# A state-space stage with transposes, splits and stores in another order, three ScalarE functions in halves, and extra products ahead of two TensorE sections

**Profiler page.** One profiled execution on the slowest core, in us unless ns is written; L12 is line 12 of the kernel. 1 busy time (PEld: TensorE's weight loads), 2 busy tenths in 40 slices (PEclk: granted clock), 3 DMA queues, 4 the chain that ended last, 5 costly groups with the idle time before them and its releaser, 6 DMA issues. The chain is left out here.

```text
span 3062.1 us, 33207 instructions
## 1 busy us (share of the span) xinstructions
PE 2443.4 (80%) x9976; PEld 1161.8 (38%) x9976; DVE 1902.4 (62%) x3089; ACT 1252.1 (41%) x2028; POOL 1384.4 (45%) x795
## 2 busy tenths in 40 slices
PE   5899999996489999955777778787786546999993
PEld 3334444433245555532222223232222123555552
DVE  3888888885432232223888889888888954322224
ACT  1455555553322222224656555564555422222220
POOL 2112222212235555404657575665767632555551
PEclk7899999998689999967889989898998776999997
DMA  3533333230641111123123130413213037111115
GB/s 85 67 47 49 49 51 52 42 43 8 244 148 45 42 45 44 40 90 96 39 82 80 48 100 28 114 27 101 73 35 87 31 99 268 48 44 44 46 44 180
DMA packets 139890, 222.39 MB, mean 73 GB/s; under 512 B 19940, under 2 KB 102756, under 8 KB 135620
## 3 DMA queue, kind: packets, MB, share of 16 engines
q1 hardware_dynamic: 119816, 178.58, 23.1%
q0 software_dynamic: 13632, 37.24, 3.9%
q10 hardware_dynamic: 6272, 4.46, 0.5%
HBM read 117.20 MB, written 44.04 MB: 53 GB/s over the span
## 5 line engine op out<-in xcount | busy, mean ns | idle before, releaser
L1195 DVE TENSOR_TENSOR_SCAN mamba_state<-mamba_decay,mamba_drive 128x512 f32<-128x512 f32 x512 | 598.5, 1209 | 182.9 <-POOL mamba_drive L1034 69.7
L1034 POOL TENSOR_TENSOR mamba_drive<-mamba_dtx,mamba_b_bc 128x2048 f32<-128x2048 f32 x128 | 579.3, 4530 | 251.6 <-DVE mamba_state L1195 230.1
L1864 PE MATMUL moe_h<-moe_w_all,moe_xs_t 128*128 x1136 | 538.6, 597 | 12.2 <-SPq L1770 12.2
L1120 ACT ACTIVATE mamba_decay<-mamba_dt,mamba_a_neg 128x512 f32<-128x512 f32 x512 | 350.2, 689 | 350.1 <-DVE mamba_state L1195 349.6
L528 DVE TENSOR_REDUCE att_negmax<-att_ring 128x1 f32<-128x512 f32 x512 | 340.7, 687 | 94.2 <-PE att_ring L673 86.2
L470 ACT ACTIVATE att_probs<-att_st 128x512 f32<-128x512 f32 x512 | 291.6, 599 | 256.6 <-PE att_ob L710 113.8
L1285 PE MATMUL mamba_ya<-mamba_state,mamba_fold 128*64 128x512 f32 x1024 | 288.7, 691 | 117.0 <-DVE mamba_state L1203 116.9
L1794 POOL TENSOR_TENSOR moe_hid<-moe_up,moe_sil 128x512 f32<-128x512 f32 x142 | 179.1, 1261 | 343.2 <-issue 315.4
L1203 DVE TENSOR_TENSOR mamba_state<-mamba_state,mamba_cb 128x1024 f32<-128x1024 f32 x256 | 306.1, 1196 | 3.3 <-PE mamba_cb L1277 3.2
L1881 PE MATMUL moe_opx<-moe_w_all,moe_hid_t 128*128 x1136 | 282.2, 391 | 2.2 <-ACT moe_hid_t L1814 2.2
L1881 PEld LDWEIGHTS moe_opx<-moe_w_all,moe_hid_t 128*128 128x128 f32 x1136 | 204.3, 189 | 135.1 <-issue 113.1
(11 more groups left out here) (251 smaller groups left out, 3296.3 us busy)
## 6 DMA issues: line engine op xcount, KB each, us to landing
moe_w_all<-in_w_all SPq DMA_DIRECT2D x16, 1536.0 KB, 16.2
mamba_dt<-mamba_padded SPq DMA_DIRECT2D x32, 512.0 KB, 7.9
mamba_dtx<-mamba_expert_rows SPq DMA_DIRECT2D x32, 512.0 KB, 8.6
mamba_b_bc<-b_rows SPq DMA_DIRECT2D x128, 128.0 KB, 2.9
att_q<-att_part SPq DMA_DIRECT2D x96, 128.0 KB, 4.8
att_k<-att_part SPq DMA_DIRECT2D x96, 128.0 KB, 5.1
moe_b_all<-in_b_all SPq DMA_DIRECT2D x16, 640.0 KB, 17.2
moe_x_rows<-x_rows SPq DMA_DIRECT2D x8, 1024.0 KB, 9.6
```

What stands on the lines that cost most here:

```text
L1034: nc.gpsimd.tensor_tensor(drive[:, m % 2, :, :], source["dtx2"][:, m % 2, :, :], over_blocks(b_bc[:, p % 2, :]), ALU.mult).then_inc(t["dri ...
L1120: nc.scalar.activation(decay[:, k % 2, :], source["dt2"][:, m % 2, i, :], ACT.Exp, scale=a_neg[:, m % 2, i, m // 2 % NP:m // 2 % NP + 1]). ...
L1195: nc.vector.tensor_tensor_scan(state[:, n % NSLOT, i, :], decay[:, i % 2, :], drive[:, n % 2, i, :], 0.0, ALU.mult, ALU.add).then_inc(t["s ...
L1864: last = nc.tensor.matmul(out[:, i % 2, :], xs_t[:, i % 2, c, :], w_all[:, bass.ds(e * WE + at + c * HID, HID)], start=(c == 0), stop=(c = ...
```

**Old kernel.**

| | us |
|---|---|
| time before, median of 3 (3059.34 to 3068.09) | 3060.12 |
| the profiled execution's own time | 3063.89 |
| its span in the profile | 3062.1 |
| VectorE scans, 512, busy | 598.5 |
| GpSimd drives, 128, busy | 579.3 |
| ScalarE decays, 512, busy | 350.2 |

**Reference program.**

```python
x = x + 0.5 * _L0_ffn_ref(_layernorm(x), ...)    # spectral mixing
x = x + _L0_attn_ref(_layernorm(x), ...)         # attention, 16 heads, 8 batches of 512 tokens
x = x + 0.5 * _L0_ffn_ref(_layernorm(x), ...)
x = x + 0.5 * _L1_ffn_ref(_layernorm(x), ...)    # 8 experts, 2 for each token
x = x + _L1_attn_ref(_layernorm(x), ...)         # the state-space stage
x = x + 0.5 * _L1_ffn_ref(_layernorm(x), ...)

def _L1_attn_ref(x, w_in, conv_w, conv_b, w_xproj, w_dt, b_dt, A_log, D, w_out, ln_g, ln_b):
    ...
    xz = xn @ w_in
    x_b, z = jnp.split(xz, 2, axis=-1)
    ...                                          # causal convolution of x_b over 4 tokens
    x_b = _silu(jnp.transpose(xc, (0, 2, 1)))
    A = -jnp.exp(A_log)
    B_mat, C_mat = jnp.split(x_b @ w_xproj, 2, axis=-1)
    dt = jax.nn.softplus(x_b @ w_dt + b_dt)

    def step(h, ins):
        dt_t, B_t, C_t, x_t = ins
        A_bar = jnp.exp(dt_t[:, :, None] * A[None])
        B_bar = dt_t[:, :, None] * B_t[:, None, :]
        h = A_bar * h + B_bar * x_t[:, :, None]
        y_t = jnp.einsum('bdn,bn->bd', h, C_t)
        return (h, y_t)
    ...
    y = y + D * x_b
    y = y * _silu(z)
    return y @ w_out + residual
```

**Patch.** In the state-space stage TensorE transposes the next batch's rows (T0, T1) ahead of the last sums of the batch before; SyncE stores the finished rows before it spreads dt, and stores B before it spreads dtx; GpSimd splits B and C after units 15 and 16 instead of 13 and 14; Silu of x, the logarithm and Silu of the gate are two halves each, with other places in ScalarE's list. In each expert stage TensorE gets products whose results nobody reads: 28 ahead of the chunk products of the routing, and 48 ahead of the first expert tile.

```diff
--- before.py
+++ after.py
@@ -916,8 +916,8 @@
                 self.use = {name: i for i, name in enumerate(uses)}
                 self.made = {"x_loaded": 48 * ahead, "x_stored": 16 * epilogue, "weights_ready": ahead, "act_step": prologue,
                              "xn_ready": ahead, "var_ready": 2 * ahead, "rstd_ready": 2 * ahead, "coef_ready": ahead, "rows_used": 2 * ahead,
-                             "pp_filled": len(uses), "pp_taken": len(uses), "xb_ready": prologue, "gate_ready": self.core,
-                             "ln_ready": prologue, "dt_ready": 2 * prologue, "dtx_ready": 2 * prologue, "dt_loaded": 64 * prologue,
+                             "pp_filled": len(uses), "pp_taken": len(uses), "xb_ready": 2 * prologue, "gate_ready": 2 * self.core,
+                             "ln_ready": 2 * prologue, "dt_ready": 2 * prologue, "dtx_ready": 2 * prologue, "dt_loaded": 64 * prologue,
                              "dtx_loaded": 64 * prologue, "b_stored": 16 * prologue, "base_stored": 16 * ahead, "base_loaded": 16 * epilogue,
                              "base_ready": ahead, "pool_step": 5 * prologue, "y_ready": epilogue}
                 self.since = since or {n: 0 for n in self.made}
@@ -994,19 +994,18 @@
                     if core:
                         for p in range(3, NP):
                             load_b(p)
-                    if prologue:
-                        spread(ph.other["dt2"], dt, "dt_ready", "dt_loaded")
                     if epilogue:
                         row = (ph.batch - 1) * S
                         sp.wait_ge(t["pp_taken"], ph.turn("O1"))
                         sp.dma_start(token_major(x_out_d[row:row + S, :]), out[:, :, :]).then_inc(t["x_stored"], 16)
                     if prologue:
-                        spread(ph.other["dtx2"], soft, "dtx_ready", "dtx_loaded")
+                        spread(ph.other["dt2"], dt, "dt_ready", "dt_loaded")
                         sp.wait_ge(t["pp_taken"], ph.turn("X"))
                         if core:
                             for k in range(2):
                                 sp.wait_ge(b_loaded[k], 16 * NP * (ph.batch + 1))
                         sp.dma_start(ph.other["b_d"], xd[0:NS, :]).then_inc(t["b_stored"], 16)
+                        spread(ph.other["dtx2"], soft, "dtx_ready", "dtx_loaded")
                         sp.wait_ge(t["b_stored"], at("b_stored", 16))
                         load_b(NP)
                         load_b(NP + 1)
@@ -1040,8 +1039,7 @@
 
                     def add_soft(i):
                         half = slice(2 * i, 2 * i + 2)
-                        if i == 0:
-                            pool.wait_ge(t["ln_ready"], at("ln_ready", 1))
+                        pool.wait_ge(t["ln_ready"], at("ln_ready", i + 1))
                         nc.gpsimd.tensor_tensor(dt[:, half, :], dt[:, half, :], soft[:, half, :], ALU.add).then_inc(t["dt_ready"], 1)
 
                     def weigh(i):
@@ -1058,8 +1056,8 @@
                             link(nc.gpsimd.tensor_copy(high[:, :], xd[:, :]))
                             link(nc.gpsimd.tensor_tensor(xd_res[:, :], xd[:, :], high[:, :], ALU.subtract))
                         else:
-                            if ph.has_unit(14):
-                                pool.wait_ge(t["drive_ready"], ph.unit(14) + 1)
+                            if ph.has_unit(16):
+                                pool.wait_ge(t["drive_ready"], ph.unit(16) + 1)
                             link(nc.gpsimd.tensor_copy(high[32:64, :], xd_res[32:64, :]))
                             link(nc.gpsimd.tensor_copy(high[64:96, :], xd_res[64:96, :]))
                             link(nc.gpsimd.tensor_tensor(high[64:96, :], xd_res[64:96, :], high[64:96, :], ALU.subtract))
@@ -1081,8 +1079,8 @@
                             add_soft(1)
                             weigh(0)
                             weigh(1)
-                        if prologue and m in (13, 14):
-                            split_b_c(m - 13)
+                        if prologue and m in (15, 16):
+                            split_b_c(m - 15)
 
             @block.scalar
             def _(act):
@@ -1120,21 +1118,24 @@
                         nc.scalar.activation(decay[:, k % 2, :], source["dt2"][:, m % 2, i, :], ACT.Exp,
                                              scale=a_neg[:, m % 2, i, m // 2 % NP:m // 2 % NP + 1]).then_inc(t["decay_ready"], 1)
 
-                    def gate_activation():
+                    def gate_activation(i):
+                        half = slice(2 * i, 2 * i + 2)
                         act.wait_ge(t["pp_taken"], at("pp_taken"))
-                        nc.scalar.activation(ph.cur["zs"][:, :, :], ph.cur["zs"][:, :, :], ACT.Silu).then_inc(t["gate_ready"], 1)
-
-                    def silu_x():
-                        act.wait_ge(t["pp_taken"], ph.turn("C3"))
-                        nc.scalar.activation(xb[:, :, :], xb[:, :, :], ACT.Silu).then_inc(t["xb_ready"], 1)
+                        nc.scalar.activation(ph.cur["zs"][:, half, :], ph.cur["zs"][:, half, :], ACT.Silu).then_inc(t["gate_ready"], 1)
+
+                    def silu_x(i):
+                        half = slice(2 * i, 2 * i + 2)
+                        act.wait_ge(t["pp_taken"], ph.turn(f"C{2 * i + 1}"))
+                        nc.scalar.activation(xb[:, half, :], xb[:, half, :], ACT.Silu).then_inc(t["xb_ready"], 1)
 
                     def exp_soft():
                         act.wait_ge(t["pp_taken"], ph.turn("D3"))
                         nc.scalar.activation(soft[:, :, :], soft[:, :, :], ACT.Exp, scale=-1.0).then_inc(t["act_step"], 1)
 
-                    def ln_soft():
+                    def ln_soft(i):
+                        half = slice(2 * i, 2 * i + 2)
                         act.wait_ge(t["act_step"], at("act_step", 1))
-                        nc.scalar.activation(soft[:, :, :], soft[:, :, :], ACT.Ln, bias=1.0).then_inc(t["ln_ready"], 1)
+                        nc.scalar.activation(soft[:, half, :], soft[:, half, :], ACT.Ln, bias=1.0).then_inc(t["ln_ready"], 1)
 
                     def normalise():
                         act.wait_ge(t["coef_ready"], at("coef_ready", 1))
@@ -1151,7 +1152,7 @@
                                                         scale=scale_r[:, q:q + 1], bias=shift_r[:, q:q + 1])
                         last.then_inc(t["base_ready"], 1)
 
-                    takes = {4: "T0", 5: "T1", 7: "I0", 11: "I1", 13: "I2", 15: "C0", 17: "C1", 21: "C2", 22: "I3", 25: "C3",
+                    takes = {2: "T0", 4: "T1", 8: "I0", 11: "I1", 13: "I2", 15: "C0", 17: "C1", 21: "C2", 22: "I3", 24: "C3",
                              29: "D0", 32: "D1", 35: "D2", 41: "D3", 49: "X", 57: "Z0", 60: "Z1", 63: "Z2", 64: "Z3"}
                     if ph.fold:
                         act.wait_ge(t["fold_done"], 1)
@@ -1163,14 +1164,14 @@
                             make_decay(k)
                         if prologue and k in takes:
                             take(takes[k])
-                        if prologue and k == 25:
-                            silu_x()
+                        if prologue and k in (19, 25):
+                            silu_x((k - 19) // 6)
                         if prologue and k == 42:
                             exp_soft()
-                        if prologue and k == 44:
-                            ln_soft()
-                        if core and k == 47:
-                            gate_activation()
+                        if prologue and k in (43, 45):
+                            ln_soft((k - 43) // 2)
+                        if core and k in (51, 53):
+                            gate_activation((k - 51) // 2)
                         if ahead and k == 59:
                             normalise()
                         if ahead and k == 63:
@@ -1312,7 +1313,7 @@
                                                         start=(k == 0), stop=(k == KC - 1))
                         if kind == "D":
                             if i == 0:
-                                pe.wait_ge(t["xb_ready"], at("xb_ready", 1))
+                                pe.wait_ge(t["xb_ready"], at("xb_ready", 2))
                             for c in range(IC):
                                 last = nc.tensor.matmul(to, w_dt[:, c, i * P:(i + 1) * P], xb[:, c, :], start=(c == 0), stop=(c == IC - 1))
                         if kind == "X":
@@ -1341,6 +1342,9 @@
                                 last = nc.tensor.matmul(pp[:, i:i + 1], w_in[:, c, i * P:(i + 1) * P], ln_b[:, c:c + 1],
                                                         start=(c == 0), stop=(c == DC - 1))
                         last.then_inc(t["fold_done"], 1)
+                    if prologue:
+                        fill("T0")
+                        fill("T1")
                     if epilogue:
                         add_half(-1, 0, True)
                     if core:
@@ -1348,8 +1352,6 @@
```

(6 more changed lines are left out.)

**Predicted.** VectorE was taken to set the state-space stage's pace, its idle time being what can be won. Waits 66 us, halves 7 and expert stages 12 summed to 85 us, so 2975 us, range 2952 to 3010.

**Effect.** Change in run time: -1.4%.

The changed kernel took 3018.45 us, median of 4 runs (3014.3 to 3023.26), beside 3060.2 us before: a ratio of 0.9858, 95% interval 0.9837 to 0.988. That is 42 us faster, half of the 85 us that were forecast. The profiled execution has a span of 3021.1 us.

The account below looks back on a forecast made before the run.

Parts of the forecast that it names:

- what bounds the stage: State-space stage: VectorE sets the pace with scans and read-outs of 1.2 us each; its idle time can be won.
- which two waits go: State-space stage: VectorE's 5.02 us behind GpSimd's split and 4.42 us behind TensorE's late first transpose should both go.
- seven phases of 5.0 and 4.4 us, 66 us: State-space stage: both waits occur in the seven phases overlapping a next batch, so removing them wins 66 us.
- Silu of x held the scans by 2.33 us: State-space stage: the whole Silu of x held scans up by 2.33 us; a half should by well under 1 us.
- halves win 1 us a batch: State-space stage: halved functions win 1 us a batch, despite six more table loads of 1.28 us in a batch.
- the forecast 7: State-space stage: the gain of the halves over all batches, 1 us a batch, 7 us in all.
- 12 us in the expert stages: Two expert stages: added products lift the clock, winning about 4 us at chunk products and 2 us at first expert product each.

**Why half of the forecast gain came.**

**The measured gain is mainly that of two changes of order.** The forecast was 85 us; the complete change gained 42 us. With TensorE's transposes first, and nothing else, the kernel took 3036.46 us (24 us less); with the stores, spreads and split moved, and nothing else, 3039.4 us (21 us less). With both, the added products, and Silu of x, the logarithm and Silu of the gate left whole, it took 3018.79 against 3063.44 us, 45 us less; the interval goes from 35 to 56 us. The times are blurred by what no change touches: in the traces, the first routing's count product began anywhere from 814.4 to 823.6 us. The state-space stage alone, from its first product to its last gate product, is steadier: it took 1118.0 us in the changed kernel and 1118.1 us in a run that differs only in products added to the expert stages. One trace of each form:

| form of the kernel | state-space stage, us | against before |
|---|---|---|
| before | 1159.1 | |
| transposes first, alone | 1135.3 | 23.8 less |
| stores, spreads and split moved, alone | 1140.9 | 18.1 less |
| both orders, added products, functions whole | 1124.2 | 34.8 less |
| the complete change (functions in halves) | 1118.0 | 41.0 less |
| the halves alone | 1165.0 | 5.9 more |

So the two orders together are worth some 35 us, 7 less than the sum of each alone; why they don't add up in full was not traced. With the new order the halves bring some 6 us more.

**Right: what bounds the stage, and which two waits go.** The forecast took VectorE's idle time in the state-space stage for what can be won, and named two waits: 5.02 us behind GpSimd's split, which waited for stored rows, and 4.42 us behind transposes that TensorE issued too late. Both are gone, and a phase shrank by as much as VectorE's waits did (136.44 to 130.03 us; 17.3 to 11.2 us).

**Wrong in size: seven phases of 5.0 and 4.4 us, 66 us.** Two waits read in one phase were multiplied by seven. The trace of before has the transposes' wait in six phases, of 4.11, 4.34, 4.42, 3.09, 3.10 and 3.29 us: 22 us instead of 31. The drive's wait is there in six, 4.73 to 5.55 us, 31 us in all; in the first overlapping phase GpSimd held nothing up there. So there were 53 us to win, and some 35 came. Of the 31 us only 18 (in the trace) to 21 (in the times) were won by moving the stores, spreads and split alone, because the next wait on the line was close behind. The spread of dtx (the copies of step size times input that GpSimd's drives read) begins as late after its products as before (4.3 us before, 4.4 us with the new order and whole functions), and ScalarE's normalisation writes where that spread reads. Without the wait for the drive ScalarE gets there 3 us early and stands (3.12 us with the stores, spreads and split moved alone), and the scans lose 2.06, 0.32 and 0.96 us in that phase, 14 us in five phases. In the complete change the halves of the logarithm and gate take the place of most of that wait.

**Wrong: that Silu of x held the scans by 2.33 us, so that halves win 1 us a batch.** In the trace of before, ScalarE loaded Silu's table while the scan waited, but Silu itself began 0.17 us after that scan; the wait behind it is 0.39 us. The profile named no releaser for the 2.33 us ("issue"), and GpSimd's drive ended 0.08 us ahead of the scan: GpSimd had stood 10.63 us in front of that drive for the variance of another batch. With the halves alone the wait is still 2.33 us; with GpSimd's inverse square root moved behind the drive on the changed kernel it fell to 1.04 us, the half Silu's own, and the kernel took 2989.89 us, 28 us less than the change by their ratios.

At the logarithm and the gate the halves cost more than the whole: two halves one scan pair apart space the scans 4.99 us apart (1769.49 to 1774.48 in the changed kernel's trace), which is ScalarE's own cycle of a load (1.28), a half (1.06), a load (1.28) and two decays (1.30), where VectorE needs 3.4 us, or 4.0 with a residual addition. On the kernel before, the halves made it 3 us slower (ratio 1.0017, 1.0002 to 1.0032). With the new order the times can't tell the two forms apart (3018.45 us in halves, 3018.79 us whole, whose interval is some 10 us wide on either side); by the traces the halves win 6 us there, near the forecast 7, but by luck. 4.4 of them come once, while the first batch is prepared and no scan runs; the other 1.8 us fit ScalarE's normalisation, which with whole functions waits longer for the spread of dtx (2.70 against 1.56 us in the phases read).

A switch of ScalarE's tables costs 1.28 us here: each load takes 1283 ns, it starts at most 0.03 us after the instruction ahead of it, and the half Silu and logarithm start 0.01 to 0.02 us after the load's end. The Trainium skill, "ScalarE: Activation LUTs", section "What ACT_TABLE_LOAD costs", gives about 1283 ns for the load, and the trace agrees. That page adds a drain of about 1380 ns to each switch; the trace has no room for it, so the measurement decides.

**Wrong: 12 us in the expert stages.** The forecast had the added products lift the granted clock, and the chunk products and the first expert product run faster for it. The clock did rise, to 1.00 ahead of the chunk products, and their time stayed at 16.9 us; in the second stage VectorE still waited 0.66 to 1.25 us for them in six of the eight chunks. Their pace is set by how their columns lie. In a run with products added for this question, one of 128 dense columns took 0.056 us and one of 128 columns at every eighth bf16 element 0.228 us, both with dense weights; weights so spread cost next to nothing (0.062 us). For the 144 columns of a chunk product that gives an estimate of 0.257 us (0.228 x 144 / 128), and it took 0.264 us (16.92 / 64). Columns and weights spread took about as long at a granted clock of 0.50 (0.233 us). The Trainium skill, "SBUF — State Buffer", section "Specifications (TRN2)", names cachelines of 16 bytes, which need two hits or more each for full bandwidth. Eight bf16 elements fill such a line, and the columns here hit each line once; the trace agrees for columns, with a price of four times (0.228 against 0.056 us). The weights hit each line once too and cost nearly nothing, and there the measurement decides. The first expert product went from 3.78 to 2.94 us in the first expert stage and to 3.50 us in the second, where TensorE waits 2.96 us for SyncE between the added products and it, and the granted clock was 0.54 while it ran. In all 0.5 us were won, not 12.

**What to carry to other kernels.**

Multiply a wait only after reading it in every phase, and look for the next wait behind it: where the other engine is 3 us from a transfer of its own, a wait of 5 us is not worth 5 us. Two gains measured alone need not add up: 24 and 18 us gave 35 together. Where a wait has no named releaser, or one that ended well before, look at the end of every input's last writer before blaming the engine that is visibly busy; here the drive ended 0.08 us ahead of the scan. A slow TensorE stretch at a low granted clock need not be slow because of the clock: compare the same instruction at both levels first.

**What the runs showed of the hardware that was not expected.**

- A bf16 product whose 128 columns lie at every eighth element took 0.228 us against 0.056 us dense, with the weights' spread of no account (0.062 us). With both spread it took 0.233 us at a granted clock of 0.50 (1.2 GHz).
- The granted clock fell from 1.00 to 0.50 while the chunk products ran without a gap (1.00 to 2516 us, 0.50 behind it), and the 64 products took 16.92 us, against 16.94 us at 0.50 throughout in the kernel before.
- A switch of ScalarE's tables delayed the next function by the 1.28 us of the load and at most 0.05 us more.
